# State-space scan and feed-forward on 8 cores: the y sum in matmuls of four tokens and 512 columns, its copy on ScalarE

### What does this kernel compute?

```
xn    = layernorm(layernorm(x)) * ln_w + ln_b
dtr, B, C = split(xn @ w_xproj)              # 64, 64, 64 columns
delta = softplus(dtr @ w_dt + b_dt)
h_t   = exp(delta_t * A) * h_(t-1) + (delta_t * xn_t) * B_t   # 256 channels x 64 states
y_t   = sum over the 64 states of h_t * C_t
x     = x + (y + layernorm(x) * Dp) @ w_out
x     = x + feed_forward(layernorm(x))       # 256 -> 64 -> 64x16 relu -> 64 -> 256
```

### What does the change do?

A matmul of the y sum now covers four tokens: its weights are a 32-column window of `c_cols` with the C of four tokens in eight columns, its moving operand the state of those four tokens (512 columns), and its sums fill all 512 columns of `y_ps`, a quarter of which are wanted. It is issued in every second slot. ScalarE copies the 512 columns to `y_tok`, and four matmuls with parts of a permutation pick the wanted sums and turn them. `make_z` then reads the tokens in order.

```diff
+    QUAD = 4
+    QUADS = TC // (G * QUAD)
+    C_STEP = 32 + 2 * QUAD
-        c_cols = sb("c_cols", [P, 2, TC, 32])
+        c_cols = sb("c_cols", [P, 2, G, QUADS * C_STEP])
+        turn_y_by = sb("turn_y_by", [P, QUAD, H2, TC // QUAD])
-        y_tok = sb("y_tok", [P, P])
+        y_tok = sb("y_tok", [P, QUAD * P])
...
+            def quad_of(k, q, g):
+                first = 1 + QUAD * (G * q + g)
+                return state[:, k, :, first:first + QUAD].rearrange("p d m -> p m d")
             def last_y_sum(st, part):
...
-                for q in range(QT):
+                for q in range(QUADS):
                     for g in range(G):
-                        t = QT * g + q
-                        last = mm(input_ps[32 * g:32 * g + 32, ch], c_cols[:, 1, t, :], state[:, 1, ch, 1 + G * q + g],
-                                  start=(q == 0), stop=(q == QT - 1))
+                        sums = input_ps[32 * g:32 * g + 32, 0:QUAD * P].rearrange("p (m d) -> p m d", m=QUAD)
+                        last = mm(sums[:, :, ch], c_cols[:, 1, g, 32 * q:32 * (q + 1)], quad_of(1, q, g)[:, :, ch],
+                                  start=(q == 0), stop=(q == QUADS - 1))
...
             def turn_y(st, k):
...
-                pe.transpose(tr_ps[:, 0:P], y_tok[:, :], ident[:, :]).then_inc(y_turned.handle, 1)
+                pe.wait_ge(*st.of(z_made, 0, k - 2))
+                for m in range(QUAD):
+                    turned = tr_ps[:, 0:P].rearrange("p (h q m) -> p m h q", h=H2, m=QUAD)
+                    last = mm(turned[:, m, :, :], y_tok[:, m * P:(m + 1) * P], turn_y_by[:, m, :, :],
+                              start=True, stop=True)
+                last.then_inc(y_turned.handle, 1)
             def y_sum(st, k, s):
                 kp = (k + 1) % 2
+                if s % 2:
+                    return
                 if s == 0:
                     pe.wait_ge(*st.of(c_placed, 0, 2 * k))
                     pe.wait_ge(*st.of(y_copied, 0, k - 1))
                     pe.wait_ge(*st.of(scanned, 0, 8 * k))
-                for n in range(2):
-                    for g in range(G):
-                        t = QT * g + 2 * s + n
-                        last = mm(y_ps[32 * g:32 * g + 32, 0:P], c_cols[:, kp, t, :], state[:, kp, :, 1 + G * (2 * s + n) + g],
-                                  start=(s == 0 and n == 0), stop=(s == UNITS - 1 and n == 1))
-                if s == UNITS - 1:
+                q = s // 2
+                for g in range(G):
+                    last = mm(y_ps[32 * g:32 * g + 32, :], c_cols[:, kp, g, 32 * q:32 * (q + 1)], quad_of(kp, q, g),
+                              start=(q == 0), stop=(q == QUADS - 1))
+                if q == QUADS - 1:
                     last.then_inc(y_summed.handle, 1)
...
# ScalarE, after place_input of the slot; copy_y leaves VectorE, where it stood before the scan
+                        for c in range(2):
+                            if slot == y_slot(st, c, 0) and is_chunk(2 * st.r + c - 2):
+                                copy_y(st, c)
+            def copy_y(st, k):
+                act.wait_ge(*st.of(y_summed, 0, k - 1))
+                act.wait_ge(*st.of(y_turned, 0, k - 2))
+                sums = y_ps if 2 * st.r + k - 2 < CHUNKS - 1 else input_ps
+                act.activation(y_tok[:, :].rearrange("p (m g q) -> p m g q", m=QUAD, g=G),
+                               sums[:, 0:QUAD * P].rearrange("p (m q g) -> p m g q", m=QUAD, g=G),
+                               ACT.Copy).then_inc(y_copied.handle, 1)
...
-                dve.tensor_copy(y_tok[:, :].rearrange("p (g q) -> p g q", g=G),
-                                sums[:, 0:P].rearrange("p (q g) -> p g q", g=G)).then_inc(y_copied.handle, 1)
...
```

More of the change, by code:

```diff
@@ L189, in build @@
          setup_dve, setup_act, setup_done, a_split, a_written, a_loaded, ffn_setup, ffn_biased, diag_made,
-         ffn_ready) = (
+         ffn_ready, y_turn_ready) = (
             sig(name, 0) for name in (
@@ L193, in build @@
                 "c_zeroed", "setup_dve", "setup_act", "setup_done", "a_split", "a_written", "a_loaded", "ffn_setup",
-                "ffn_biased", "diag_made", "ffn_ready"))
+                "ffn_biased", "diag_made", "ffn_ready", "y_turn_ready"))
         exponent_filled = sig("exponent_filled", 16)
@@ L601, in step @@
                     pe.wait_ge(a_loaded.handle, 16 * G)
+                if r == LAG - 1:
+                    pe.wait_ge(y_turn_ready.handle, 1)
                 if r == LAG:
@@ L897, in step @@
                     for s in range(UNITS):
-                        for c in range(2):
-                            if UNITS * k + s == y_slot(st, c, 0) and is_chunk(2 * r + c - 2):
-                                copy_y(st, c)
                         if is_chunk(2 * r + k):
@@ L936, in make_z @@
                 tokens = slice(k * TC, (k + 1) * TC)
-                dve.tensor_tensor(z_t[:, :, tokens].rearrange("p h (q g) -> p h q g", g=G),
-                                  tr_ps[:, 0:P].rearrange("p (g q h) -> p h q g", g=G, h=H2),
-                                  xd_t[:, (st.r - 1) % RING, :, tokens].rearrange("p h (q g) -> p h q g", g=G),
+                dve.tensor_tensor(z_t[:, :, tokens], tr_ps[:, 0:P].rearrange("p (h t) -> p h t", h=H2),
+                                  xd_t[:, (st.r - 1) % RING, :, tokens],
                                   ALU.add).then_inc(z_made.handle, 1)
@@ L949, in place_c @@
                     rows = slice(h * NS, (h + 1) * NS)
-                    dst = c_cols[rows, k, :, :].rearrange("p (g q) c -> p g (q c)", g=G)
-                    dve.tensor_copy(dst[:, :, h:h + 34 * (QT - 1) + 1:34],
+                    dst = c_cols[rows, k, :, :].rearrange("p g (q c) -> p g q c", c=C_STEP)
+                    dve.tensor_copy(dst[:, :, :, h:h + 2 * QUAD - 1:2],
                                     c_t[rows, st.r % C_RING, k * TC:(k + 1) * TC]
-                                    .rearrange("p (q g) -> p g q", g=G)).then_inc(c_placed.handle, 1)
+                                    .rearrange("p (q g m) -> p g q m", g=G, m=QUAD)).then_inc(c_placed.handle, 1)
             def prepare(st, slot):
@@ L1060, in w2_diagonals @@
                 pool.wait_ge(diag_made.handle, 1)
+                for m in range(QUAD):
+                    rows_of = ident[:, :].rearrange("p (g q m h) -> p m h q g", g=G, q=QUADS, m=QUAD)
+                    op = pool.tensor_copy(turn_y_by[:, m, :, :].rearrange("p h (q g) -> p h q g", g=G),
+                                          rows_of[:, m, :, :, :])
+                op.then_inc(y_turn_ready.handle, 1)
                 for n in range(NK):
```

### What does the profiler show before the change?

How to read it: one execution, slowest core, us unless ns; L and a number is a source line. 1 busy time by engine, 2 the same in 40 slices (tenths; PEclk the granted TensorE clock), 3 DMA queues, 4 the chain that set the end, 5 groups by cost and what they waited for, 6 DMA issues and landing times.

```text
span 853.9 us, 17088 instructions; the slowest of 8 cores (844.5 to 853.9 us)
## 1 busy us (share of the span) xinstructions
PE 695.7 (81%) x6720; PEld 367.6 (43%) x6720; DVE 735.1 (86%) x761; ACT 623.8 (73%) x898; POOL 240.1 (28%) x176
## 2 busy tenths in 40 slices
PE   0547696979889797979889797988979798999995
PEld 0313343535444453535444453544435353444463
DVE  8316999998999989898988989898998989999981
ACT  0337696878968687887968687896868788887923
POOL 6411514150421515141241414042141514111010
PEclk9999798999999899999989999998999999999996
DMA  2322222222121112222112222212121221211000
GB/s 65 79 58 59 67 48 70 43 82 48 57 59 48 64 44 76 48 69 53 49 61 49 66 48 77 53 58 60 41 69 44 72 49 62 54 54 45 22 15 12
DMA packets 72003, 46.88 MB, mean 55 GB/s; under 512 B 56042, under 2 KB 62380, under 8 KB 71852
## 3 DMA queue, kind: packets, MB, share of 16 engines
q1 hardware_dynamic: 71924, 45.80, 19.4%
HBM read 34.05 MB, written 11.73 MB: 54 GB/s over the span
## 4 chain that ended last, share of the span: by engine, by line
PE 40%; DVE 39%; issue 11%; ACT 6%; SPq 2%; DMA 1%; POOL 0%; DVEq 0%; POOLq 0%; ACTq 0%
DVE state L910 26%; PE y_ps L593 14%; PE input_ps L554 8%; PE exponent_ps L541 6%; ACT decay L754 2%; DVE x_ln L984 2%; ACT state L742 2%; PE post_ps L716 2%; PE post_ps L692 1%; ACT hidden L842 1%; PE proj_ps L645 1%; PE proj_ps L642 1%; PE post_ps L723 1%; DVE xn_t L997 1%; PE proj_ps L656 1%
## 5 line engine op out<-in xcount | busy, mean ns | idle before, releaser
L910 DVE TENSOR_TENSOR_SCAN state<-decay,state 128x1040 f32<-128x1040 f32 x256 | 594.8, 2345 | 40.3 <-ACT decay L754 36.8
L742 ACT ACTIVATE state<-input_ps 128x1024 f32<-128x1024 f32 x252 | 284.4, 1129 | 132.8 <-PE input_ps L554 131.3
L593 PE MATMUL y_ps<-state,c_cols 128*32 128x128 f32 x3968 | 281.0, 411 | 81.3 <-DVE y_tok L929 74.3
L754 ACT ACTIVATE decay<-exponent_ps 128x1024 f32<-128x1024 f32 x252 | 265.3, 1053 | 14.5 <-PE exponent_ps L541 13.4
L593 PEld LDWEIGHTS y_ps<-state,c_cols 128*32 128x32 f32 x3968 | 125.2, 120 | 166.7 <-issue 135.9
L541 PE MATMUL exponent_ps<-delta_rows,a_rows 128*128 128x256 bf16 x1008 | 157.2, 280 | 19.5 <-ACT decay L754 19.0
L554 PE MATMUL input_ps<-dx_rows,b_rows 128*128 128x512 bf16 x504 | 161.2, 403 | 2.3 <-ACT state L742 2.3
L1054 POOL COPY state<-state 128x64 f32<-128x64 f32 x56 | 47.0, 839 | 367.7 <-DVE state L910 367.7
L541 PEld LDWEIGHTS exponent_ps<-delta_rows,a_rows 128*128 128x128 bf16 x1008 | 88.8, 100 | 84.5 <-ACT decay L754 57.7
L554 PEld LDWEIGHTS input_ps<-dx_rows,b_rows 128*128 128x128 bf16 x504 | 29.6, 99 | 111.4 <-issue 85.1
L355 POOL CAST delta_parts_sb<-sp_t 128x256 bf16<-128x256 f32 x15 | 33.6, 2241 | 88.6 <-DVE sp_e L351 88.6
(11 more groups left out here) (124 smaller groups left out, 553.9 us busy)
## 6 DMA issues: line engine op xcount, KB each, us to landing
b_rows<-b_parts SPq DMA_DIRECT2D x128, 72.0 KB
dx_rows<-dx_parts SPq DMA_DIRECT2D x128, 72.0 KB
delta_rows<-delta_parts SPq DMA_DIRECT2D x256, 36.0 KB
b_parts<-b_parts_sb SPq DMA_DIRECT2D x64, 48.0 KB, 1.9
dx_parts<-dx_parts_sb SPq DMA_DIRECT2D x64, 48.0 KB, 2.0
delta_parts<-delta_parts_sb SPq DMA_DIRECT2D x32, 96.0 KB, 2.2
x_in<-in_x SPq DMA_DIRECT2D x16, 128.0 KB, 2.3
x_res<-in_x SPq DMA_DIRECT2D x16, 128.0 KB, 2.2
```

Source lines behind the costliest of these rows:

```text
L593: last = mm(y_ps[32 * g:32 * g + 32, 0:P], c_cols[:, kp, t, :], state[:, kp, :, 1 + G * (2 * s + n) + g], start=(s == 0 and n == 0), stop= ...
L742: act.activation(state[:, (k + 1) % 2, :, 1 + 2 * G * s:1 + 2 * G * (s + 1)], filled[:, :].rearrange("p (t d) -> p d t", t=2 * G), ACT.Cop ...
L754: act.activation(decay[:, s % 4, :, 1:W], exponent_of(st, k, s)[:, :].rearrange("p (d t) -> p d t", t=TC), ACT.Exp).then_inc(decay_made.ha ...
L910: dve.tensor_tensor_scan(stretch, decay[:, s % 4, :, :].rearrange("p d t -> p (d t)"), stretch, 0.0, ALU.mult, ALU.add).then_inc(scanned.h ...
```

### How fast was the old version?

| what | value |
|---|---|
| time, median of 3 runs | 854.35 us (854.02 to 855.62) |
| profiled execution, its own time | 856.0 us, span of its slowest core 853.9 us |
| busy, of the span | VectorE 735.1 us, TensorE 695.7, ScalarE 623.8, GpSimd 240.1 |
| chain that ended last | TensorE 40%, VectorE 39%, issue 11%, ScalarE 6% |
| y sum on the chain (L593) | 14% of the span |
| add after the projection (L1007) | idle 17.4 us before it, 17.3 of it for TensorE's L692 |
| ScalarE copy from PSUM, mean of one | 128x256: 376 ns (L800); 128x1024: 1129 ns (L742) |

### What did the forecast say?

VectorE was taken to bound the steady stretch, TensorE close behind. Savings of 7.9 us of copies, about 8 of 42 us of waits on TensorE and 2 in the last sum made 18, so 836 us, range 815 to 858.

### Faster or slower?

New time over old: 1.0377, so slower.

The changed kernel takes 886.9 us, median of 4 runs (886.34 to 887.81), against 854.7 before in the same comparison: 1.0377 times as long, 95% interval 1.0359 to 1.0395. The profiled execution took 886.89 us; the span of its slowest core is 885.1 us, 31.2 longer than before.

What follows compares the result with a forecast made beforehand.

Steps and rivals of the forecast that it cites:

- the price of a 512-column matmul: TensorE's y sums: about 0.17 us per 512-column matmul, eight about 1.6 us with the end, against twice 1.1 before.
- The gain: TensorE per chunk: an estimated 2.4 us less from wider matmuls, less 0.3 for the four-part transpose.
- The turn: Four-part transpose of the y tile on TensorE: 0.3 us more per chunk.
- where the doubled slot goes: Sums come in every second slot, so one slot grows and part of the gain goes into ScalarE's waiting; no size given.
- VectorE's waits on TensorE: Scans and the add after the output projection: about 8 of the 42 us of waits go away.
- Moving the copy: The 30 copies leave VectorE, saving 7.9 us; ScalarE gains about 0.65 us of work a chunk.
- TensorE's wait for that copy: 74.3 us ahead of the sums, nearly all waiting for a chunk's last scan, so TensorE starts only a copy earlier.
- The way to end slower that was named: Strided read holds eight matmuls 2.2 us or more, delaying scan inputs and decays: near 870 us; slower overall had 0.16.
- The last sum: The program's final y sum on TensorE: 2 us saved.

### Why was the prediction wrong?

The prediction was 836 us, 815 to 858, with 0.77 on faster; the kernel takes 886.9, 32 us longer than before.

**The main cause: the sums of two slots stand in one block.** In every second slot TensorE now sums for 2.0 us between the exponent matmuls and the matmuls that fill the scan's input. Exponents and inputs have one buffer each in PSUM, the memory that TensorE writes, so ScalarE can't go on (idle before its input copy: 164.4 us for 132.8), the next decays come late and VectorE's scans wait (69.3 us for 40.3). With the old matmuls and the old copy, bunching the sums in this way and nothing else took the kernel from 854.4 to 879.0 us. The other way round, cutting the changed kernel's blocks into halves of 256 columns, one half in each slot with all four column groups, took it from 886.9 to 861.1 us. Both put 25 us on the place of the sums.

**The step that failed first: the price of a 512-column matmul.** The prediction took one matmul's duration, 0.41 us, off a burst of sixteen and found 0.05 us each at 128 columns, 0.03 at 64, and so 0.17 at 512, or 1.6 us for a pair of slots. In the trace eight take 2.03 us, with 1.96 from their start to the start of what follows. The error was in taking the 0.41 off. The trace of before has, behind a burst of sixteen:

```profile
441.27 1.17 PE L593 MATMUL y_ps<-state,c_cols 128*32 128x128 f32 x16
442.37 0.60 PE L554 MATMUL input_ps<-dx_rows,b_rows 128*128 128x512 bf16 x2
```

So sixteen hold TensorE for 1.10 us or 0.07 each, which against 0.03 at half the width is all columns and no fixed part. The gain was to be 2.4 us of TensorE a chunk. It was four times 2 x 1.10 - 1.96, 0.96 us, and little of that is due to the width: 32 of the old matmuls in one block hold TensorE for 2.00 us, so joining two bursts gave 0.20 us of the 0.24, and a quarter as many instructions 0.04.

**The turn was mis-sized as well.** It was priced at 0.3 us more a chunk; its eight instructions take 0.97 us for the 0.27 of the single transpose, 0.7 more. The timelines, first of the changed kernel with the turn's weight loads (PEld), then of the kernel before:

```profile
446.00 1.08 PEld L592 LDWEIGHTS tr_ps<-turn_y_by,y_tok 128*128 128x128 f32 x8
...
446.21 0.97 PE L592 MATMUL tr_ps<-turn_y_by,y_tok 128*128 128x32 f32 x8
```

```profile
439.24 0.27 PE L580 MATMUL tr_ps<-ident,y_tok 128*128 128x128 f32 x1
```

That leaves 0.26 us of TensorE per chunk, some 8 us in all, and the busy time shows not even that: the sums' fell from 281.0 to 254.5 us, the turn's rose from 8.8 to 31.3, and TensorE's in all went from 695.7 to 696.6. With the single transpose put back the changed kernel took 877.4 us: the turn costs 9.5 us of time.

**The step that failed in consequence: where the doubled slot goes.** The prediction let one slot grow and part of the gain go into ScalarE's waiting, without a term for it in the sum, and had VectorE's waits on TensorE fall by about 8 us. There was hardly a gain to eat, and the waits rose: the scans' from 40.3 to 69.3 us and that of the add after the projection from 17.4 to 27.7. This step, which the sum gave no cost, is the one that measured about 25 us.

**What held.** Moving the copy was priced at 7.9 us; moved alone it took the old kernel from 854.4 to 847.3, 7.1 less. TensorE's wait for that copy was read as nearly all a wait for the last scan of a chunk, and with the copy moved it fell only from 81.3 to 76.1 us. The way to end slower that was named is the one that came about, a strided read that holds eight matmuls at 2.2 us or more (2.03 measured) and a doubled slot that delays inputs and decays; it was priced at about 870, under half of its cost. The last sum was to give 2 us and gave nothing: 4.05 us for 3.98.

The separate costs, 25.8 us for the block and 9.5 for the turn, less 7.1 for the copy, make 28.2 of the 32.2 us. The other 4 weren't isolated; the ScalarE copy being of 512 columns (621 ns) instead of 128 (338 ns in the kernel that moved the copy alone) is one candidate, not shown.

**Why the wider matmuls aren't quicker.** Fed with 512 columns that lie side by side in another tile (so that what is summed is no longer y), the same eight matmuls take 1.07 us in place of 2.03, and the kernel 839.2 us. So the read of the state, whose channels stand 65 elements apart, sets the pace, and the change keeps that read. Other engines' use of `state` isn't what slows it: the last sum of the program, during which VectorE is busy for 0.6 us, GpSimd for 0.2 and ScalarE not at all, reads at the same pace, 4.05 us for twice the columns. The run also read the same 512 columns again and again, and no run rules out that this helped; the output projection's two matmuls of 256 float32 columns side by side, which take 0.44 us in the changed kernel's trace, speak against it. The Trainium skill, page "SBUF — State Buffer", section "Door 1: The DMA port swizzle", says that SBUF is read in 16-byte lines and that each access that crosses to a new line pays. A step of 65 float32 elements does so at every column, and these two blocks agree in direction, 2.03 against 1.07 us.

### What carries over to other kernels?

Before fewer, wider instructions are credited with time, divide a burst by its columns, from its first start to the start of what follows, at two widths; if time per column is the same, there is no instruction cost to save. A sum that fills the shadow of another engine's copy is worth its place: if work is gathered into every second turn of a loop with single buffers, its total may stay the same and the loop still gets longer. Reorder such work only by pieces that fit the shadow, and price an added permutation with its weight loads.

### What did the runs show of the hardware?

A matmul of the sum fills 32 of the 128 partitions, one of four column groups. The pace of the strided sums, from a block's first start to the start of the matmul behind it, is 1.9 to 2.1 ns per column of one column group, whatever the width, the number of instructions or the number of groups at work:

| block | columns per group | us | ns per column |
|---|---|---|---|
| before: 16 of 128, four groups | 512 | 1.10 | 2.1 |
| before, last sum: 128 of 64, four groups | 2048 | 3.91 | 1.9 |
| before, bunched: 32 of 128, four groups | 1024 | 2.00 | 2.0 |
| after: 8 of 512, four groups | 1024 | 1.96 | 1.9 |
| after, last sum: 32 of 256, four groups | 2048 | 3.98 | 1.9 |
| after, dealt over both slots: 8 of 256, four groups | 512 | 1.07 | 2.1 |
| 4 of 512, two groups | 1024 | 1.93 | 1.9 |
| 8 of 512 side by side, four groups | 1024 | 1.00 | 1.0 |

Columns per group are instructions times width over the groups. That half as many groups gain nothing was not expected: the changed kernel with its 512-column matmuls dealt over the slots, two groups in each, took 1007.8 us, TensorE's sums being busy for 497.3 us in place of 254.5. The Trainium skill, page "TensorE: Matmul & The Clock Gate", section "Measured speedup vs the span model", models the time of a pack of matmuls in different groups as that of one of them and about 4 ns for each further one; the 1.93 us of two groups and the 1.96 of four agree.

The strided pace doesn't follow the granted clock either: in the kernel before, a burst of sixteen took 1.14 us in a stretch at a granted clock of 0.50 and 1.17 in one at 1.00, the lower and the upper of TensorE's two levels.
